# The second SAGE stage of a four-layer graph network: four buffers at every DMA, distances of up to eight rounds, and another order of the work on each engine

## What was changed

Source rows, own rows, residual rows, edge rows and both outputs get four buffers; what goes from engine to engine keeps two. The loads' waits for free buffers move from the group before the last to the fourth last. The greatest distance becomes 8, the distances are set anew on each engine, and so is the order within a round. The loop over the rounds is unrolled by four in place of two.

```diff
-            last = nc.vector.bn_aggr(self.mv[b][:, j, :], self.stats[:, j, :])
+            last = nc.vector.bn_aggr(self.mv[b % 2][:, j, :], self.stats[:, j, :])
...
-    def __init__(self, kit, k, ctx, edge_attr, E, turn_bank, bank):
+    def __init__(self, kit, k, ctx, edge_attr, E, turn_bank, bank, ring):
...
-        self.rows = [kit.sb(f"ep_rows{b}", [T, G, self.A], F32, ctx) for b in range(2)]
+        self.ring = ring
+        self.rows = [kit.sb(f"ep_rows{b}", [T, G, self.A], F32, ctx) for b in range(ring)]
...
-        self.out = [kit.sb(f"ep_out{b}", [T, W], F32, ctx) for b in range(2)]
+        self.out = [kit.sb(f"ep_out{b}", [T, W], F32, ctx) for b in range(ring)]
...
-        self.stored = [kit.sem(f"ep_stored{b}") for b in range(2)]
-        self.row_in = [kit.sem(f"ep_row_in{b}") for b in range(2)]
+        self.stored = [kit.sem(f"ep_stored{b}") for b in range(ring)]
+        self.row_in = [kit.sem(f"ep_row_in{b}") for b in range(ring)]
...
     def load(self, sp):
         def stage(g, h, b):
-            need(sp, self.turned, g - 1)
+            need(sp, self.turned, g + 1 - self.ring)
...
-    LAG = 6
+    LAG = 8
+    RING = 4
     name = "s2"
     with ExitStack() as ctx:
-        def pair(n):
-            return [kit.sb(f"{name}_{n}{b}", [T, W], F32, ctx) for b in range(2)]
-
-        XS, XD, XDT, AG, BASE, MIX, HR, XR, Y, OUT = (pair(n) for n in "XS XD XDT AG BASE MIX HR XR Y OUT".split())
+        def bufs(n, count):
+            return [kit.sb(f"{name}_{n}{b}", [T, W], F32, ctx) for b in range(count)]
+
+        XS, XD, XR, OUT = (bufs(n, RING) for n in "XS XD XR OUT".split())
+        XDT, AG, BASE, MIX, HR, Y = (bufs(n, 2) for n in "XDT AG BASE MIX HR Y".split())
...
-        edges = EdgeProduct(kit, k, ctx, edge_attr, E, B[4], B[5])
+        edges = EdgeProduct(kit, k, ctx, edge_attr, E, B[4], B[5], RING)
...
-        own_in, x_in, stored = ([kit.sem(f"{name}_{n}{b}") for b in range(2)] for n in ("own_in", "x_in", "stored"))
+        own_in, x_in, stored = ([kit.sem(f"{name}_{n}{b}") for b in range(RING)] for n in ("own_in", "x_in", "stored"))
...
                 steps(pool, k.NG, LAG, lambda at: rounds(
-                    at, [(0, src_g.stage_ahead(pool, lambda g, h, b: [(s_turned, g - 1)], k.NG))]))
+                    at, [(0, src_g.stage_ahead(pool, lambda g, h, b: [(s_turned, g + 1 - RING)], k.NG))]), RING)
...
                 def load(g, h, b):
-                    need(sp, d_turned, g - 1)
+                    need(sp, d_turned, g + 1 - RING)
                     sp.dma_start(tiles(XD[b]), edge_rows(k.tab[0], g, k.N)).then_inc(own_in[b], 16)
 
                 def load_x(g, h, b):
-                    need(sp, added, g - 1)
+                    need(sp, added, g + 1 - RING)
...
-                steps(sp, k.NG, LAG, lambda at: rounds(at, [(0, load), (0, edges.load(sp)), (3, load_x), (4, edges.store(sp)), (LAG, store)]))
+                steps(sp, k.NG, LAG, lambda at: rounds(at, [(0, load), (0, edges.load(sp)), (4, load_x), (5, edges.store(sp)), (LAG, store)]), RING)
...
-                        last = nc.tensor.matmul(B[3][:, j * T:(j + 1) * T], XDT[b][:, j * T:(j + 1) * T], k.wr2[:, :],
+                        last = nc.tensor.matmul(B[3][:, j * T:(j + 1) * T], XDT[b % 2][:, j * T:(j + 1) * T], k.wr2[:, :],
...
                 steps(pe, k.NG, LAG, lambda at: rounds(at, [
-                    (2, turn_s), (1, turn_d), (2, edges.product(pe)), (3, mul_a), (1, edges.turn(pe)), (2, mul_b)]))
+                    (2, turn_d), (2, turn_s), (2, edges.turn(pe)), (3, mul_b), (3, mul_a), (3, edges.product(pe))]), RING)
...
                 steps(act, k.NG, LAG, lambda at: rounds(at, [
-                    (5, lambda g, h, b: ln.root(act, k.eps[:, 0:1], g, b)), (2, edges.take(act)), (1, edges.copy(act)),
-                    (2, copy_base), (1, copy_own), (3, relu),
-                    (5, scale)]))
+                    (4, copy_base), (7, lambda g, h, b: ln.root(act, k.eps[:, 0:1], g, b)), (2, copy_own),
+                    (4, edges.take(act)), (2, edges.copy(act)), (5, relu), (7, scale)]), RING)
...
                 steps(dve, k.NG, LAG, lambda at: rounds(at, [
-                    (2, total), (3, mix), (4, add_x), (5, lambda g, h, b: ln.invert(dve, g, b)), (4, measure)]))
+                    (4, mix), (2, total), (6, add_x), (7, lambda g, h, b: ln.invert(dve, g, b)), (6, measure)]), RING)
```

More of the change, by code:

```diff
@@ L149, in root @@
         act.wait_ge(self.moments, g + 1)
-        self.kit.nc.scalar.activation(self.std[b][:, :], self.mv[b][:, :, 1], ACT.Sqrt,
+        self.kit.nc.scalar.activation(self.std[b % 2][:, :], self.mv[b % 2][:, :, 1], ACT.Sqrt,
                                       bias=eps).then_inc(self.rooted, 1)
@@ L157, in invert @@
         dve.wait_ge(self.rooted, g + 1)
-        nc.vector.reciprocal(self.rstd[b][:, :], self.std[b][:, :]).then_inc(self.inverted, 1)
+        nc.vector.reciprocal(self.rstd[b % 2][:, :], self.std[b % 2][:, :]).then_inc(self.inverted, 1)
         dve.wait_ge(self.inverted, 2 * g + 1)
-        nc.vector.scalar_tensor_tensor(self.shift[b][:, :], self.mv[b][:, :, 0], -1.0, self.rstd[b][:, :],
+        nc.vector.scalar_tensor_tensor(self.shift[b % 2][:, :], self.mv[b % 2][:, :, 0], -1.0, self.rstd[b % 2][:, :],
                                        ALU.mult, ALU.mult).then_inc(self.inverted, 1)
@@ L166, in scale @@
         for j in range(G):
-            last = self.kit.nc.scalar.activation(out[:, j, :], x[:, j, :], ACT.Identity, bias=self.shift[b][:, j:j + 1],
-                                                 scale=self.rstd[b][:, j:j + 1])
+            last = self.kit.nc.scalar.activation(out[:, j, :], x[:, j, :], ACT.Identity, bias=self.shift[b % 2][:, j:j + 1],
+                                                 scale=self.rstd[b % 2][:, j:j + 1])
         last.then_inc(self.done, 1)
@@ L1455, in finish @@
     def finish(self, sp):
-        for b in range(2):
-            sp.wait_ge(self.stored[b], 16 * ((self.k.NG - b + 1) // 2))
+        for b in range(self.ring):
+            sp.wait_ge(self.stored[b], 16 * ((self.k.NG - b + self.ring - 1) // self.ring))
     def turn(self, pe):
@@ L1478, in stage @@
             act.wait_ge(self.turned, g + 1)
-            self.nc.scalar.activation(self.turned_rows[b][:, :], self.turn_bank[0:self.A, :],
+            self.nc.scalar.activation(self.turned_rows[b % 2][:, :], self.turn_bank[0:self.A, :],
                                       ACT.Copy).then_inc(self.copied, 1)
@@ L1486, in stage @@
             need(pe, self.taken, g)
-            multiply_rows(self.nc, self.bank, self.turned_rows[b], self.k.we[:, :], self.multiplied)
+            multiply_rows(self.nc, self.bank, self.turned_rows[b % 2], self.k.we[:, :], self.multiplied)
         return stage
@@ L1536, in store @@
                     sp.dma_start(edge_rows(k.tab[1], g, k.N), tiles(OUT[b])).then_inc(stored[b], 16)
-                steps(sp, k.NG, LAG, lambda at: rounds(at, [(0, load), (0, edges.load(sp)), (3, load_x), (4, edges.store(sp)), (LAG, store)]))
+                steps(sp, k.NG, LAG, lambda at: rounds(at, [(0, load), (0, edges.load(sp)), (4, load_x), (5, edges.store(sp)), (LAG, store)]), RING)
                 edges.finish(sp)
-                for b in range(2):
-                    sp.wait_ge(stored[b], 16 * ((k.NG - b + 1) // 2))
+                for b in range(RING):
+                    sp.wait_ge(stored[b], 16 * ((k.NG - b + RING - 1) // RING))
             @block.tensor
@@ L1566, in mul_a @@
                     pe.wait_ge(summed, g + 1)
-                    multiply_rows(nc, B[2], AG[b], k.wl2[:, :], a_mul)
+                    multiply_rows(nc, B[2], AG[b % 2], k.wl2[:, :], a_mul)
                 steps(pe, k.NG, LAG, lambda at: rounds(at, [
-                    (2, turn_s), (1, turn_d), (2, edges.product(pe)), (3, mul_a), (1, edges.turn(pe)), (2, mul_b)]))
+                    (2, turn_d), (2, turn_s), (2, edges.turn(pe)), (3, mul_b), (3, mul_a), (3, edges.product(pe))]), RING)
             @block.scalar
@@ L1576, in copy_own @@
                     act.wait_ge(d_turned, g + 1)
-                    nc.scalar.activation(XDT[b][:, :], B[1][:, :], ACT.Copy).then_inc(xdt, 1)
+                    nc.scalar.activation(XDT[b % 2][:, :], B[1][:, :], ACT.Copy).then_inc(xdt, 1)
                 def copy_base(g, h, b):
@@ L1581, in copy_base @@
                     act.wait_ge(b_mul, g + 1)
-                    nc.scalar.activation(BASE[b][:, :], B[3][:, :], ACT.Copy).then_inc(base, 1)
+                    nc.scalar.activation(BASE[b % 2][:, :], B[3][:, :], ACT.Copy).then_inc(base, 1)
                 def relu(g, h, b):
@@ L1586, in relu @@
                     act.wait_ge(mixed, g + 1)
-                    nc.scalar.activation(HR[b][:, :], MIX[b][:, :], ACT.Relu).then_inc(hr, 1)
+                    nc.scalar.activation(HR[b % 2][:, :], MIX[b % 2][:, :], ACT.Relu).then_inc(hr, 1)
                 def scale(g, h, b):
@@ L1591, in scale @@
```

(17 more changed lines are left out.)

## What the kernel has to compute

```python
def _sage_conv(h, src, dst, Wl, bl, Wr, n_nodes):
    msg = h[src]
    agg = jax.ops.segment_sum(msg, dst, num_segments=n_nodes)
    deg = jax.ops.segment_sum(jnp.ones((src.shape[0],), h.dtype), dst, num_segments=n_nodes)
    agg = agg / jnp.maximum(deg, 1.0)[:, None]
    return agg @ Wl + bl + h @ Wr
...
h = jax.nn.relu(_sage_conv(x, src, dst, Wl1, bl1, Wr1, n))
h = jax.nn.relu(_sage_conv(h, src, dst, Wl2, bl2, Wr2, n))
...
# x: (50000, 128) float32, 25000 edges sorted by dst, edge attributes (25000, 16)
x = _layernorm(x + sage(x)); x = _layernorm(x + gat(x)); x = _layernorm(x + gcn(x)); x = _layernorm(x + gin(x))
# in gin: e = (edge_feat @ We1 + be1) @ We2 + be2
```

## The kernel as it stood

| what | value |
|---|---|
| median of 3 runs | 2663.08 us (2662.46 to 2670.04) |
| profiled execution | 2662.1 us, span 2660.4 us |
| mix of the stage, first to last group | 895.2 to 1196.3 us |
| 950 to 1000 us, busy: PE / DVE / ACT / POOL | 42.44 / 35.31 / 35.08 / 31.00 us of 50 |
| 950 to 1000 us, granted clock, DMA share, rate | 0.90, 0.74, 212 GB/s |

### Its profile

One profiled execution on the slowest core, in us unless ns is written; L12 is line 12 of the kernel. 1 busy time (PEld: TensorE's weight loads), 2 busy tenths in 40 slices (PEclk: granted clock), 3 DMA queues, 4 the chain that ended last, 5 costly groups with the idle time before them and its releaser, 6 DMA issues. The chain is left out here.

```text
span 2660.4 us, 61506 instructions
## 1 busy us (share of the span) xinstructions
PE 2141.8 (81%) x12452; PEld 1626.7 (61%) x12452; DVE 2026.8 (76%) x5260; ACT 1828.0 (69%) x6996; POOL 1644.8 (62%) x1705
## 2 busy tenths in 40 slices
PE   0599999999998688886999349979997878778883
PEld 0266666666666577774555238868886555556552
DVE  6779999999999576776999887859998333367672
ACT  0389999999999466675555115648988666667772
POOL 1177777777775565646777112358784777737776
PEclk9599999999999798987999659989999999989996
DMA  1067888888887677764555009977776888744441
GB/s 37 4 219 257 258 267 266 261 269 262 269 258 257 178 215 200 213 199 133 148 145 149 25 5 288 329 216 234 236 237 197 240 240 239 233 144 121 122 123 48
DMA packets 645094, 514.88 MB, mean 194 GB/s; under 512 B 88315, under 2 KB 529010, under 8 KB 644996
## 3 DMA queue, kind: packets, MB, share of 16 engines
q1 hardware_dynamic: 600658, 426.24, 51.3%
q0 software_dynamic: 43904, 87.26, 13.0%
q10 hardware_dynamic: 462, 0.60, 0.1%
HBM read 259.32 MB, written 256.90 MB: 194 GB/s over the span
## 5 line engine op out<-in xcount | busy, mean ns | idle before, releaser
L966 POOL DMA_INDIRECT dn_XD<-x,dn_ends x196 | 197.0, 1005 | 148.0 <-DMA x_own<-dn_XD 102.0
L2232 POOL DMA_INDIRECT out<-gi_OUT,gi_now x196 | 229.7, 1172 | 95.0 <-issue 50.6
L966 POOL DMA_INDIRECT dn_XS<-x,dn_ends x196 | 201.5, 1028 | 98.1 <-DMA dn_ends<-ends_i 51.6
L841 POOL DMA_INDIRECT lg_XS<-tab,lg_src_now x196 | 204.5, 1043 | 85.7 <-issue 58.2
L823 POOL DMA_INDIRECT s_XS<-tab,s_src_now x196 | 186.3, 950 | 110.1 <-PE s_bank L760 55.0
L1045 PE MATMUL dn_bank<-pair_mix,dn_YT 128*128 128x256 f32 x784 | 195.3, 392 | 60.2 <-DVE dn_YT L1150 60.2
L823 POOL DMA_INDIRECT gc_XS<-tab,gc_src_now x196 | 204.5, 1043 | 53.8 <-issue 45.3
L880 ACT ACTIVATE dn_sp_square<-dn_Y 128x128 f32<-128x128 f32 x784 | 230.5, 303 | 2.0 <-DVE dn_Y L1181 2.0
L823 POOL DMA_INDIRECT ga_XS<-tab,ga_src_now x196 | 186.1, 950 | 62.4 <-issue 58.7
L1045 PEld LDWEIGHTS dn_bank<-pair_mix,dn_YT 128*128 128x128 f32 x784 | 141.0, 190 | 98.2 <-DVE dn_YT L1150 82.9
L1700 PE MATMUL ga_bank<-w_cat,ga_DFT 128*128 128x396 f32 x392 | 156.4, 523 | 5.0 <-DVE ga_Z L1779 5.0
(11 more groups left out here) (411 smaller groups left out, 7611.9 us busy)
## 6 DMA issues: line engine op xcount, KB each, us to landing
dn_X<-x SPq DMA_DIRECT2D x98, 256.0 KB
tab<-dn_X1R SPq DMA_DIRECT2D x98, 256.0 KB
tab<-dn_H1R SPq DMA_DIRECT2D x98, 256.0 KB
tab<-dn_X2R SPq DMA_DIRECT2D x98, 256.0 KB
tab<-dn_X3R SPq DMA_DIRECT2D x98, 256.0 KB
x_own<-dn_XD SPq DMA_DIRECT2D x98, 128.0 KB
tab<-dn_HR SPq DMA_DIRECT2D x98, 128.0 KB
s_XD<-tab SPq DMA_DIRECT2D x49, 256.0 KB
```

The lines of the kernel that those rows point to most:

```text
L841: pool.indirect_dma_start(self.bufs[b][:, j * T:(j + 1) * T], None, self.table, bass.IndirectOffsetOnAxis(ap=self.now[b][:, j:j + 1], axis ...
L966: pool.indirect_dma_start(buf[b][:, j * T:(j + 1) * T], None, x, bass.IndirectOffsetOnAxis(ap=ends[b][:, j, which:which + 1], axis=0)).the ...
L2232: pool.indirect_dma_start(out, bass.IndirectOffsetOnAxis(ap=now[b][:, j:j + 1], axis=0), OUT[b][:, j * T:(j + 1) * T], None, bounds_check= ...
```

## Timing with the edit

The kernel now needs 0.92% less time.

The changed kernel takes 2640.42 us (median of 5 runs, 2630.23 to 2646.51) against 2663.08 us (2658.7 to 2670.04): a ratio of 0.9908, 95% interval 0.9885 to 0.9931, so it is 0.9% faster. The profiled execution took 2637.79 us, with a span of 2636.1 us. In it the mixes of the stage, one a group, start between 891.1 and 1163.7 us, 272.6 us from first to last, where they took 301.1 us before: 28.5 us less. The span became 24.3 us shorter, so the stage accounts for all of it.

The account below looks back on a forecast made before the run. No engine was full before; a loop within one round would set 5.6 to 5.8 us a group. About 27 us saved over 49 groups, less some 4 us of draining, gives 2640 us, 2618 to 2656 in eight cases of ten.

Parts of the forecast that it names:

- a loop within the round: Second SAGE stage, new order: base copy, mix, scan, addition, inversion and scaling take 5.33 us, plus 0.3 to 0.5 us.
- a ring of short waits: Second SAGE stage before the change: no engine full; TensorE, GpSimd and ScalarE wait for one another, 6.05 to 6.3 us a group.
- the difference of 0.55 us a group: Second SAGE stage: 5.6 to 5.8 us a group against 6.05 to 6.3, 27 us over 49 groups.
- "Four buffers take away": Second SAGE stage: GpSimd's wait for the transpose and ScalarE's for the edge product's store go, about 1 us a group.
- "If that were all": Second SAGE stage without the new loop: the pace falls to that of TensorE or GpSimd, 5.1 to 5.4 us.
- Two more rounds of draining, 4 us: Second SAGE stage: the longer distances add two rounds of draining, some 4 us off the 27 us saved.

## Looking back

### Why the prediction was right, and where its reasons fell short

**The main cause.** In the kernel before, TensorE's granted clock fell to half in the second SAGE stage again and again, and TensorE's products were in the loop that set the pace. Two rounds from the trace of before show it; first their windows, and two microseconds out of the first (us, busy us of PE, PEld, DVE, ACT and POOL, the clock, the DMA share, GB/s):

```profile
1017.20:1024.45 7.25, 6.45 (x37) 5.47 (x37) 4.21 (x16) 4.50 (x11) 3.99 (x5) 0.76 0.64 185
1024.45:1030.06 5.61, 4.81 (x38) 4.17 (x38) 3.92 (x14) 4.50 (x11) 3.99 (x5) 1.00 0.67 194
1020.00:1022.00 2.00, 2.00 (x11) 1.54 (x10) 0.84 (x4) 0.23 (x2) 1.83 (x3) 0.50 0.72 197
```

Then TensorE's timeline in the first of them, and the base copy that waits for the end of its products:

```profile
1015.80 0.60 PE L760 MATMUL s_bank<-ident,s_XS 128*128 128x128 f32 x4
1017.20 0.66 PE L760 MATMUL s_bank<-ident,s_XD 128*128 128x128 f32 x4 [0.80 <-ACT s_XDT L1577]
1017.78 1.15 PE L767 MATMUL s_bank<-we,ep_turned_rows 16*128 16x128 f32 x8
1018.87 2.03 PE L767 MATMUL s_bank<-wl,s_AG 128*128 128x128 f32 x8
...
1023.32 0.60 ACT L1582 ACTIVATE s_BASE<-s_bank 128x512 f32<-128x512 f32 x1 [0.94 <-PE s_bank L1560]
```

TensorE waits for ScalarE's copy of the own rows, which follows the base copy, which waits for TensorE: that is the loop. Both rounds do the same work with the same wait of 0.80 us for the copy; the one at a mean clock of 0.76 takes 1.64 us longer. Each of the 18 falls began 1.7 to 2.6 us after TensorE had come back from such a wait. Of 48 rounds 18 were of the long kind, so the falls cost about 18 x 1.6 = 29 us, and the mixes (from the start of the first to the start of the last) got 28.5 us shorter. With two products that nobody reads put into TensorE's wait of 0.80 us, and nothing else changed, the long rounds went from 18 to 3, the mixes from 301.1 to 279.9 us and the kernel to 0.9942 of its time (0.9925 to 0.9960), where the change gives 0.9908. That is 21.2 of 28.5 us in the stage, and 0.58 of 0.92% of the kernel. With the four buffers put alone into the old order nothing was gained (0.9994, 0.9964 to 1.0023): ScalarE's wait for the store went, but in the profiled execution, one of the slowest, the clock sank to 0.81. With the new order and two buffers the mixes took 276.5 us at a clock of 0.98. It is not a matter of the profiled executions alone: over a whole execution the mean granted clock was 0.919 to 0.931 in 36 runs of the kernel before, 0.918 to 0.930 with four buffers alone, 0.930 to 0.936 with the idle stretch filled, and 0.933 to 0.938 in the five runs of the changed kernel.

The new order also makes a fall cheap, as far as the traces show it: TensorE is not in its loop. With the new order and two buffers the clock stood at 0.50 from 945.1 to 951.9 us, and the base copies in that stretch still started 5.71 us apart; the next round took 6.32 us. With VectorE's inversion put behind the measuring, rounds with and without a fall took the same 7.2 to 7.3 us. So the changed kernel would probably have gained something even if its clock had gone on falling; how much was not measured, as it stood at 1.00 from 940 to 1130 us.

The Trainium skill, in TensorE: Matmul & The Clock Gate, Part 1, says of this gate that "the default state is throttled, and activity releases the throttle"; its section "A second HAM failure mode" tells of another kernel, in which short idle spells between groups of products make the clock oscillate. This case's trace agrees: 0.50 and 1.00 by turns, with TensorE busy 4.81 of the 5.61 us of a short round, and 0.50 from 1200 to 1220 us, behind the stage, with TensorE busy 3.08 of 20 us.

**The new pace of 5.6 to 5.8 us a group, from a loop within the round: right.** The prediction had five operations, from the base copy to the scaling, in a loop of 5.33 us and gave 0.3 to 0.5 us to the small operations and semaphores. The round takes 5.70 us. With the measuring put ahead of the inversion, 1.41 us into the loop, the round took 7.2 us and the kernel 1.0186 of the time of before. With the inversion at the head of the round ScalarE's wait for it vanished and the mixes took 262.5 us in place of 272.6.

**The pace before, 6.05 to 6.3 us from "a ring of short waits": the step that failed.** The average was read rightly, and so the difference of 0.55 us a group came out right: it measured 28.5 / 48 = 0.59 us. But the average was made of 20 rounds of 5.6 to 5.7 us, 18 of about 7.2 us and nine between. At the full clock and with no wait for the store the old order, at 5.6 us, was a little quicker than the new, at 5.70 us. The granted clock, 0.90 from 950 to 1000 us in the profile of before, was shown and not used.

**"Four buffers take away" about 1 us a group: wrong.** GpSimd's wait for the transpose followed from the pace and did not set it: with four buffers in the old order it was still there, 58.5 us from 940 to 1180 us against 46.8 us before. ScalarE's wait for the store was off the path in most rounds; the rounds of 6.0 to 6.6 us, 7 of 48 before, are gone with four buffers. As a whole, four buffers alone moved the kernel by nothing that can be measured. On top of the new order they are worth something: 4 us between the mixes (276.5 against 272.6 us), 6.6 us from the first gather to the last store (305.8 against 299.2 us), and by the ratios, 0.9956 and 0.9908, up to 13 us of the kernel; one profiled execution of each does not settle which.

**"If that were all", 5.1 to 5.4 us: not reached.** With the inversion at the head of VectorE's round that loop is cut, but the measuring, the root and the inversion closed another at 5.47 us.

**Two more rounds of draining, 4 us: 3 us measured, and made good at the stage's start.** From the last mix to the last store's issue it took 11.2 us in place of 8.2, but from the first gather to the first mix 15.4 us in place of 18.5. From the first gather to the last store's issue the stage went from 327.8 us (876.7 to 1204.5) to 299.2 us (875.7 to 1174.9), 28.6 us less, as much as the mixes alone. The saving in the whole span is 24.3 us, because the stages around it took some 4 us more in this execution; the kernel's runs differ by more than that. So 2640 us came out at 2640.42 us, partly by luck: an allowance that the stage did not need stood against some 4 us around it that were not foreseen.

What stays open is why the clock falls in the old order and not in the new. TensorE is idle no less in a round of the changed kernel: 0.80 us before, in one piece; after, 0.52 and 0.23 us in one round and 0.74 and 0.20 us in the next. One filling product took the long rounds from 18 to 8, although waits of 1.00 and 1.29 us remained in its trace without a fall behind them. The length of one idle stretch alone does not decide it; whether the order of the products between the stretches does was not tested.

### What to carry to other kernels

Before a mean pace is explained by waits, list the rounds one by one: two kinds of round with the same work and the same waits, 5.6 and 7.2 us here, point to the clock, and the window of one round shows it. A fall of the clock costs time where TensorE is in the loop that sets the pace: 1.6 us in the old order, next to nothing where VectorE and ScalarE closed a loop of 7.2 us. Then look for the engines that need one another twice within a round: the sum along that loop is the new pace, whatever the distances of the rest. Here idle stretches of TensorE of 0.80 us were followed by falls that cost 1.6 us, and filling such a stretch is a cheap way to find that out.

### What the runs showed that was not expected

Taking a wait away did not make the stage faster: with four buffers and the old order the mixes took 316.0 us against 301.1, with 31 falls of the clock in place of 18, though in one of that kernel's slowest executions. And two products without any use, 0.59 us a round out of TensorE's idle time, made the stage 21.2 us shorter.
